# Attention stage of a macaron block on one core: the experts' rows reach x by accumulating DMAs issued from GpSimd, and VectorE's small pieces stand in another order

## The diff under test

The eight `combine` pieces of VectorE, the SBUF buffer `moe`, and the loads of `moe_rows` on the SyncE queue are gone. GpSimd issues one accumulating DMA for each chunk instead, straight into x: those of chunks 0 to 5 one after the other as soon as all the experts' rows are stored, ahead of its small memsets and its first `pow`, and those of chunks 6 and 7 behind the second rewriting of the ones in `mono`. `stats` waits for the DMA of its chunk. `mono` is split into two pieces, `powers` (five products) and `coef` (one), and several pieces of PIECES stand behind other sums.

```diff
@@ -1094,32 +1094,33 @@
 ]
 
 PIECES = [
-    {0: [("combine", 3), ("stats", 3)], 1: [("read", 2, 0), ("read", 2, 1), ("norm", 3)],
-     2: [("read", 2, 2), ("read", 2, 3), ("keep", 0, 0)], 3: [("recip", 0, 0, 0), ("recip", 0, 0, 1), ("mono", 2)]},
-    {0: [("divide", 0, 0), ("keep", 0, 1), ("read", 3, 0), ("high", 2)], 1: [("read", 3, 1), ("low", 2)],
+    {0: [("read", 2, 0), ("stats", 3)], 1: [("read", 2, 1), ("norm", 3)],
+     2: [("read", 2, 2), ("read", 2, 3), ("keep", 0, 0)],
+     3: [("recip", 0, 0, 0), ("recip", 0, 0, 1), ("powers", 2), ("coef", 2)]},
+    {0: [("read", 3, 0), ("divide", 0, 0), ("keep", 0, 1), ("high", 2)], 1: [("read", 3, 1), ("low", 2)],
      2: [("read", 3, 2), ("queries", 2)], 3: [("read", 3, 3), ("recip", 0, 1, 0), ("recip", 0, 1, 1)],
      4: [("divide", 0, 1)], 5: [("recip", 1, 0, 0)], 6: [("add", 0, 0), ("recip", 1, 0, 1)],
      7: [("divide", 1, 0), ("add", 0, 1)]},
-    {1: [("recip", 1, 1, 0)], 2: [("recip", 1, 1, 1), ("divide", 1, 1)], 3: [("mono", 3)], 4: [("high", 3)],
-     5: [("low", 3), ("queries", 3)], 6: [("add", 1, 0), ("combine", 4)], 7: [("add", 1, 1), ("recip", 2, 0, 0)],
-     8: [("recip", 2, 0, 1)], 9: [("divide", 2, 0)], 10: [("stats", 4)], 11: [("norm", 4), ("combine", 5)]},
+    {1: [("recip", 1, 1, 0)], 2: [("recip", 1, 1, 1), ("divide", 1, 1)], 3: [("powers", 3)], 4: [("coef", 3)],
+     5: [("high", 3), ("low", 3)], 6: [("add", 1, 0), ("queries", 3)], 7: [("add", 1, 1), ("recip", 2, 0, 0)],
+     8: [("recip", 2, 0, 1)], 9: [("divide", 2, 0)], 10: [("stats", 4)], 11: [("norm", 4)]},
     {1: [("read", 4, 0), ("recip", 2, 1, 0)], 2: [("read", 4, 1), ("recip", 2, 1, 1)],
-     3: [("read", 4, 2), ("divide", 2, 1), ("stats", 5)], 4: [("read", 4, 3), ("norm", 5)], 5: [("add", 2, 0), ("mono", 4)],
-     6: [("add", 2, 1), ("high", 4)], 7: [("low", 4), ("queries", 4), ("combine", 6)],
-     8: [("read", 5, 0)], 9: [("read", 5, 1), ("recip", 3, 0, 0)], 10: [("read", 5, 2), ("recip", 3, 0, 1)],
-     11: [("read", 5, 3), ("divide", 3, 0), ("stats", 6)], 12: [("mono", 5)],
-     13: [("high", 5), ("combine", 7)], 14: [("low", 5)], 15: [("queries", 5), ("norm", 6)]},
+     3: [("read", 4, 2), ("divide", 2, 1), ("stats", 5)], 4: [("read", 4, 3), ("norm", 5)],
+     5: [("add", 2, 0), ("powers", 4)], 6: [("add", 2, 1), ("coef", 4)], 7: [("high", 4), ("low", 4)],
+     8: [("read", 5, 0), ("queries", 4)], 9: [("read", 5, 1), ("recip", 3, 0, 0)], 10: [("read", 5, 2), ("recip", 3, 0, 1)],
+     11: [("read", 5, 3), ("divide", 3, 0), ("stats", 6)], 12: [("powers", 5)],
+     13: [("coef", 5), ("high", 5)], 14: [("low", 5)], 15: [("queries", 5), ("norm", 6)]},
     {0: [("recip", 3, 1, 0), ("recip", 3, 1, 1)], 1: [("read", 6, 0), ("read", 6, 1), ("divide", 3, 1)],
      2: [("read", 6, 2), ("read", 6, 3), ("keep", 4, 0)],
-     3: [("recip", 4, 0, 0), ("add", 3, 0), ("add", 3, 1), ("mono", 6)]},
-    {0: [("recip", 4, 0, 1), ("divide", 4, 0), ("keep", 4, 1)], 1: [("high", 6)], 2: [("low", 6)],
-     3: [("queries", 6), ("recip", 4, 1, 0), ("recip", 4, 1, 1)], 4: [("divide", 4, 1)],
-     5: [("stats", 7)], 6: [("add", 4, 0), ("recip", 5, 0, 0)],
+     3: [("recip", 4, 0, 0), ("add", 3, 0), ("add", 3, 1), ("powers", 6), ("coef", 6)]},
+    {0: [("recip", 4, 0, 1)], 1: [("divide", 4, 0), ("keep", 4, 1)], 2: [("high", 6)],
+     3: [("low", 6), ("recip", 4, 1, 0)], 4: [("recip", 4, 1, 1), ("queries", 6)],
+     5: [("divide", 4, 1), ("stats", 7)], 6: [("add", 4, 0), ("recip", 5, 0, 0)],
      7: [("recip", 5, 0, 1), ("divide", 5, 0), ("add", 4, 1), ("norm", 7)]},
     {1: [("read", 7, 0), ("recip", 5, 1, 0)], 2: [("read", 7, 1), ("recip", 5, 1, 1)],
-     3: [("read", 7, 2), ("divide", 5, 1)], 4: [("read", 7, 3)], 5: [("add", 5, 0), ("mono", 7), ("high", 7)],
-     6: [("add", 5, 1), ("low", 7)], 7: [("queries", 7)], 8: [("recip", 6, 0, 0)], 9: [("recip", 6, 0, 1)],
-     10: [("divide", 6, 0)]},
+     3: [("read", 7, 2), ("divide", 5, 1)], 4: [("read", 7, 3)], 5: [("add", 5, 0), ("powers", 7)],
+     6: [("add", 5, 1), ("coef", 7), ("high", 7)], 7: [("low", 7), ("queries", 7)], 8: [("recip", 6, 0, 0)],
+     9: [("recip", 6, 0, 1)], 10: [("divide", 6, 0)]},
     {1: [("recip", 6, 1, 0)], 2: [("recip", 6, 1, 1)], 3: [("divide", 6, 1)], 5: [("add", 6, 0)], 6: [("add", 6, 1)],
      9: [("recip", 7, 0, 0)], 10: [("recip", 7, 0, 1)], 11: [("divide", 7, 0)], 12: [("next_stats",)],
      14: [("next_norm",)]},
@@ -1151,7 +1152,6 @@
     V = sb("V", [P, V_RING, D])
     wvp = sb("wvp", [P, KD, NPROJ])
     bpb = sb("bpb", [P, H * DEPTH])
-    moe = sb("moe", [P, TT, D])
     stats = sb("stats", [P, TT, 6])
     var2, rstd2 = mem["var"][:, 0], mem["rstd"][:, 0]
     mv, var, rstd, y = mem["mv"][:, 0], var2[:, 0, :], rstd2[:, 0, :], mem["y"]
@@ -1161,7 +1161,6 @@
     Kf, Qf = sb("Kf", [P, TT * H, 4 * NF], F16), sb("Qf", [P, TT * H, 4 * NF], F16)
 
 
-    early_moe = {1: V[:, 4 * TT:5 * TT, :], 2: V[:, 5 * TT:6 * TT, :]}
     raw_o = V[:, 4 * TT - KD:4 * TT, :]
     S = [ps(f"S{i}", [P, 2, CH]) for i in range(NP2)]
     cx = [ps(f"cx{i}", [P, CH]) for i in range(2)]
@@ -1170,10 +1169,10 @@
 
     early_banks = (dn, misc)
 
-    s = split_sems(sems, nc, "a", "w_in zp_done combined chain var_ready rstd_ready y_ready turned yT_ready proj_done v_read z_read "
+    s = split_sems(sems, nc, "a", "w_in zp_done chain var_ready rstd_ready y_ready turned yT_ready proj_done v_read z_read "
                    "th_ready f_chain mono_used mono_one kf_ready qf_ready kT_done qT_done pv_done summed "
                    "den_done dd_ready cx_kept norm_chain divided ctx_hid ctx_ready wo_hid wo_split wo_done added")
-    moe_in = [sems.enter_context(nc.semaphore(f"a_moe_in{i}")) for i in range(3)]
+    moe_in = [sems.enter_context(nc.semaphore(f"a_moe_in{i}")) for i in range(NC)]
     s_done = [sems.enter_context(nc.semaphore(f"a_s_done{i}")) for i in range(NP2)]
     exp_done = [sems.enter_context(nc.semaphore(f"a_exp_done{i}")) for i in range(NP2)]
 
@@ -1226,21 +1225,11 @@
         return read_in[n] * 2 + 3
 
     def sync(sp):
-        def moe_chunk(n):
-            return moe_rows[n * CH:(n + 1) * CH, :].rearrange("(t p) d -> p t d", p=P)
-
-        def load_moe(n):
-            sp.wait_ge(s["combined"], 1 if n == 3 else n)
-            sp.dma_start(moe[:], moe_chunk(n)).then_inc(moe_in[0], 16)
-
         sp.wait_ge(ffn.sems["stored"], 16 * TT * NE)
-        sp.dma_start(moe[:], moe_chunk(0)).then_inc(moe_in[0], 16)
         sp.dma_start(wvp[:, :, 0:D], Wv.rearrange("(k p) n -> p k n", p=P)).then_inc(s["w_in"], 16)
         sp.dma_start(wvp[:, :, D:NPROJ], Wp.rearrange("(k p) n -> p k n", p=P)).then_inc(s["w_in"], 16)
         sp.dma_start(raw_o, Wo.rearrange("(k p) n -> p k n", p=P)).then_inc(s["w_in"], 16)
         sp.dma_start(bpb[:], whole(bp, P)).then_inc(s["w_in"], 16)
-        for n in (1, 2):
-            sp.dma_start(early_moe[n], moe_chunk(n)).then_inc(moe_in[n], 16)
 
         def turn_features(n):
             b, c = n // QC, n % QC
@@ -1260,20 +1249,19 @@
                 sp.dma_start_transpose(QT[:, c % 2, :, t * P:(t + 1) * P],
                                        Qf[:, t * H:(t + 1) * H, :].rearrange("p h f -> p (h f)")).then_inc(s["qT_done"], 16)
 
-        load_moe(3)
-        turn_features(0)
-        turn_features(1)
-        load_moe(4)
-        turn_features(2)
-        turn_features(3)
-        load_moe(5)
-        load_moe(6)
-        turn_features(4)
-        load_moe(7)
-        for n in range(5, NC):
+        for n in range(NC):
             turn_features(n)
 
     def gpsimd(pool):
+        def add_moe(n):
+
+            pool.wait_ge(ffn.sems["updated"], n + (1 if n < NC - 1 else 2))
+            nc.gpsimd.dma_start(x_all[:, n * TT:(n + 1) * TT, :],
+                                moe_rows[n * CH:(n + 1) * CH, :].rearrange("(t p) d -> p t d", p=P),
+                                accum_op=ALU.add).then_inc(moe_in[n], 16)
+
+        for n in range(NC - 2):
+            add_moe(n)
         nc.gpsimd.memset(coef[:, 0:1], sqrt(subset_coefficient(0)))
         for m in range(1, DEPTH + 1):
             i = nc.gpsimd.memset(coef[:, 2 ** (m - 1):2 ** m], sqrt(subset_coefficient(m)))
@@ -1298,6 +1286,8 @@
         one_again(0)
         power(2)
         one_again(1)
+        add_moe(NC - 2)
+        add_moe(NC - 1)
         for m in range(NS // 2):
             for what, *args in pieces.get(m, ()):
                 if what == "stats":
@@ -1561,15 +1551,8 @@
                 v.tensor_scalar(y[:, t, :], x_all[:, t, :], mv[:, t, 0:1], rstd2[:, 1, t:t + 1],
                                 ALU.subtract, ALU.mult)
 
-        def combine(n):
-            dve.wait_ge(moe_in[n if n in (1, 2) else 0], 16 * (1 if n < 3 else n - 1))
-            dve.wait_ge(ffn.sems["updated"], n + (1 if n < NC - 1 else 2))
-            rows = x_all[:, n * TT:(n + 1) * TT, :]
-            add = early_moe.get(n, moe[:])
-            v.tensor_tensor(rows, rows, add, ALU.add).then_inc(s["combined"], 1)
-
```

(19 more changed lines are left out.)

## The computation

```python
x = x + 0.5 * _L0_ffn_ref(_layernorm(x), ...)
x = x + _L0_attn_ref(_layernorm(x), Wp, bp, Wv, Wo)
x = x + 0.5 * _L0_ffn_ref(_layernorm(x), ...)
# in the feed-forward block
out = res_mlp_out * coef[:, :1] + moe_out * coef[:, 1:]
out = out + residual
# in the attention (H = 8, DEPTH = 5, T = 2048)
paths = sigmoid(x @ Wp + bp)
agree = pq * pk + (1.0 - pq) * (1.0 - pk)
sim = cumprod(agree, axis=-1).sum(axis=-1) / DEPTH
attn = softmax(where(causal_mask, -inf, sim))
return (attn @ V) @ Wo
```

## Baseline

| | |
|---|---|
| time, median of 3 runs | 1275.72 us (1274.97 to 1276.13) |
| profiled execution | 1276.76 us, span 1274.7 us |
| PE busy | 1195.0 us (94%) |
| DVE busy | 901.4 us (71%) |
| ACT busy | 686.2 us (54%) |
| POOL busy | 271.7 us (21%) |
| mean granted TensorE clock | 0.97 of full speed |

### Profiler output for the unedited kernel

One profiled execution on the slowest core, in us unless ns is written; L12 is line 12 of the kernel. 1 busy time (PEld: TensorE's weight loads), 2 busy tenths in 40 slices (PEclk: granted clock), 3 DMA queues, 4 the chain that ended last, 5 costly groups with the idle time before them and its releaser, 6 DMA issues. The chain is left out here.

```text
span 1274.7 us, 28490 instructions
## 1 busy us (share of the span) xinstructions
PE 1195.0 (94%) x11141; PEld 884.0 (69%) x11141; DVE 901.4 (71%) x1963; ACT 686.2 (54%) x998; POOL 271.7 (21%) x321
## 2 busy tenths in 40 slices
PE   7999499999999989999999999969997799999998
PEld 5888288899989844344343443348886588899987
DVE  5867048888876777887779786668762348878874
ACT  4545044554544466786867778844552244554553
POOL 3643600311212000000000000016617200322422
PEclk9999689999999999999999999979998799999999
DMA  9603203443413344040443040035006113664622
GB/s 278 192 1 108 100 18 100 157 153 120 140 49 102 67 84 68 19 84 2 84 69 62 8 68 2 2 99 124 18 17 207 50 34 117 147 150 116 151 54 50
DMA packets 144992, 110.58 MB, mean 87 GB/s; under 512 B 73132, under 2 KB 132856, under 8 KB 144888
## 3 DMA queue, kind: packets, MB, share of 16 engines
q1 hardware_dynamic: 135672, 92.27, 27.8%
q0 software_dynamic: 9216, 16.85, 5.9%
HBM read 57.59 MB, written 34.73 MB: 72 GB/s over the span
## 5 line engine op out<-in xcount | busy, mean ns | idle before, releaser
L299 ACT ACTIVATE f_h<-f_up,vecT 128x512 f32<-128x512 f32 x256 | 176.5, 689 | 433.8 <-PE f_up L288 361.3
L1501 ACT ACTIVATE a_probs<-a_S 128x1024 f32<-128x1024 f32 (+3 forms) x320 | 273.0, 900 | 69.4 <-PE a_S L1394 35.2
L309 DVE TENSOR_TENSOR f_h_lo<-f_h,f_h_hi 128x512 fp32r<-128x512 f32 x256 | 176.1, 690 | 186.0 <-ACT f_h_hi L299 146.9
L1684 DVE TENSOR_TENSOR a_probs<-a_probs 128x2048 f32<-128x2048 f32 (+2 forms) x78 | 147.5, 1891 | 42.1 <-ACT a_probs L1501 38.3
L299 ACT ACTIVATE f_h_hi<-f_up,vecT 128x512 fp32r<-128x512 f32 x256 | 174.7, 682 | 0.0
L320 PE MATMUL f_down<-f_w_hi,f_h_hi 128*128 128x256 f32 x512 | 147.8, 289 | 8.3 <-issue 7.6
L322 PE MATMUL f_down<-f_w_hi,f_h_lo 128*128 128x256 f32 x512 | 146.6, 286 | 8.5 <-issue 8.5
L321 PE MATMUL f_down<-f_w_lo,f_h_hi 128*128 128x256 f32 x512 | 146.6, 286 | 5.3 <-issue 5.2
L320 PE MATMUL f_down<-f_ew_hi,f_h_hi 128*128 128x256 f32 x512 | 143.7, 281 | 3.3 <-DVE f_h_lo L309 3.3
L1411 PE MATMUL a_cx<-a_probs,a_V 128*32 128x512 f32 (+3 forms) x1280 | 145.5, 531 | 0.4 <-DVE a_dd L1662 0.4
L321 PE MATMUL f_down<-f_ew_lo,f_h_hi 128*128 128x256 f32 x512 | 142.9, 279 | 0.0
(11 more groups left out here) (199 smaller groups left out, 2234.1 us busy)
## 6 DMA issues: line engine op xcount, KB each, us to landing
f_aT_all<-in_L_ffn_inter_w SPq DMA_DIRECT2D x32, 512.0 KB, 4.2
f_aT_all<-in_L_ffn_output_w SPq DMA_DIRECT2D x32, 512.0 KB, 5.1
slots_in<-f_zeros SPq DMA_DIRECT2D x16, 516.0 KB, 12.8
f_aT_all<-slots_in SPq DMA_DIRECT2D x16, 516.0 KB, 5.1
out<-x_all SPq DMA_DIRECT2D x9, 512.0 KB
x_all<-in_L_attn_x SPq DMA_DIRECT2D x8, 512.0 KB, 8.9
moe_rows<-f_zeros SPq DMA_DIRECT2D x8, 512.0 KB, 8.0
a_moe<-moe_rows SPq DMA_DIRECT2D x6, 512.0 KB, 4.3
```

What stands on the lines that cost most here:

```text
L299: i = self.nc.scalar.activation(to, self.up_ps[k % UP_BANKS][:], ACT.Gelu_apprx_tanh, bias=bias)
L309: nc.vector.tensor_tensor(lo, h, hi, ALU.subtract).then_inc(self.h_split, 1)
L1501: nc.scalar.activation(probs[:, q % P_RING, hp * 2:hp * 2 + 2, lo:CH], S[hp][:, :, lo:CH], ACT.Exp).then_inc(exp_done[hp], 1)
L1684: v.tensor_tensor(total, total, probs[:, (q + 1) % P_RING, :, lo:CH], ALU.add).then_inc(s["summed"], 1)
```

## Forecast, written ahead of the run

The prediction took TensorE to bound the stretch from the experts to the attention's end. It summed 1275.7 - 4 (shorter waits) + 1 (stall) = 1272.7 us, with a range of 1267 to 1285 us.

## Timing with the edit

The kernel needs nearly the same time, 0.40% more.

The changed kernel takes 1280.57 us (median of 9 runs, 1276.60 to 1283.87), the kernel before 1275.03 us beside it: a ratio of 1.0040, 95% interval 1.0027 to 1.0053. It is slower, by about 5 us.

What follows compares the result with a forecast made beforehand.

Steps and rivals of the forecast that it cites:

- TensorE bounds this stretch: From the experts to the attention's end, TensorE was said to be busy in nine tenths of nearly every slice.
- half of the 8.2 us: In the attention, removed additions and spread pieces would shorten TensorE's waits for VectorE by perhaps half, about -4 us.
- the six early DMAs: On GpSimd's queue from about 394.0 us, six issues would end near 401.7 us, before the first pow at 403.76 us.
- 1 us of stall: Allowance beside the MLP for a slower accumulation or a longer issue, +1 us.
- The first accumulation: Issued by 395 us, it would land near 400 to 402 us, just when the statistics at 401.66 us want it.
- The rival: Before the MLP, issue costs by the row: six take some 23 us, kernel ends near 1285 us; chance of slower 0.28.
- The step that failed: It placed all added work on GpSimd's queue, pricing only six DMAs beside the MLP, with 1 us of stall allowed.

## Looking back

### Why the prediction was wrong

The time was forecast to fall by 3 us, to 1272.7 us; it rose by about 5 us, to 1280.57 us. **The main cause is where the last two accumulating DMAs stand.** They are issued at 446.3 us, at the moment when the transposes of chunk 1's features need the DMA engines. The key transposes took 11.43 us to issue in place of 6.50 us, TensorE stood still for 4.75 us before the scores of chunk 1, and then ran at a granted clock of 0.50 (1.2 GHz) from 466 to 471 us. Moving these two DMAs behind the transposes of chunk 2, and nothing else, took 7.5 us off and made the kernel faster than the one before (ratio 0.9981). That shows their place as the cause. That what they share with the transposes is the DMA engines is read from the transposes' landing times and is the likely way, but no run isolates it. The Trainium skill says in "DMA: Bandwidth & Descriptors", section "SWDGE vs HWDGE vs iDMA", that DMAs issued from GpSimd and from SyncE feed different queues in each DMA engine, which serves them in turn. The trace agrees: with both at work the key transposes landed after 8.7 us at the median and not 4.6.

Point by point:

- That TensorE bounds this stretch, so that VectorE's work counts only where TensorE waits for it, was right: VectorE lost 8.6 us of work and TensorE's busy time moved by 0.6 us.
- The gain was forecast as half of the 8.2 us that TensorE waited for VectorE, -4 us. That was right in kind and too small. The waits fell from 8.2 to 0.4 us, and in the profiled executions the stretches without a new wait gained 8.8 us (3.37 us from the first scores to the end of the first group of steps, 5.46 us from the second group to the thirteenth). A short wait can cost more than itself: in the kernel before the granted clock was 0.66 from 456 to 461 us, behind a wait of 1.83 us. About half of the gain, 4.0 us, was there with the accumulating DMAs and VectorE's pieces in the old order; the new order gave the other 4.8 us.
- The forecast had the six early DMAs, at 0.96 + 0.30 us each, end before GpSimd's first pow, and they did: they took 1.33 us each. It allowed 1 us of stall. VectorE's statistics waited 0.91 us, and the stretch from the last scatter of the experts' rows to the first scores grew by 0.8 us, by up to 1.8 us in the kernels of the experiments. The first accumulation landed 8.3 us after its issue, later than the 5 to 7 us forecast. The rival, an issue whose cost grows with the rows and delays the MLP by 13 us (13.7 us by its own times of the pow), is refuted by the same 1.33 us for 512 rows. The upper end of the range, 1285 us, came from this rival, so it is luck that the measured time lies inside the range.
- The step that failed is the one that puts all that is added on GpSimd's queue and ends the sum with +1 us. It priced the issue and the landing of the early six DMAs and left out the other two and whatever shares the DMA engines with them. In its place the runs showed a cost of about 7 us between the first two groups. The code showed both before the run: the late two stand behind the second rewriting of the ones, which waits for chunk 1's low features, and the same piece of VectorE also releases the key transposes.
- A second term was missing. The new order puts chunk 7's features behind later sums, while TensorE arrives earlier. The key transposes of chunk 7 were issued 0.83 us later than before (751.47 against 750.64 us) with TensorE 2.35 us ahead, so it waited 3.40 us and again fell to a clock of 0.50. With those pieces alone in the old order the kernel took 3.3 us less. Both repairs together took 10.2 us off, to a ratio of 0.9960.

The balance in the profiled executions is 4.17 us won up to the end of the first group, 7.28 us lost in the second, 5.46 us won up to the thirteenth, and 4.97 us lost in the fourteenth: 2.62 us late. The medians differ by 5.5 us and the profiled executions by 3.3 us, since that of the kernel before lies 1.7 us above its median and that of the changed kernel 0.5 us below. The changed kernel's profiled execution was 1.63 us ahead at the last scatter of the experts' rows, where the two programs do not differ yet, so from there to the last group it lost 4.25 us and not 2.62. The last 0.7 us arise behind the attention, where the profiled executions of all eight kernels scatter by nearly 4 us (433.8 to 437.6 us from the last group's end), so nothing can be read from them.

### What to carry to other kernels

A transfer that leaves one engine's queue for another can still hold up transfers of other queues, so look at what is in flight at the moment of its release, above all transfers on which the next stage waits: here 1 MB, first needed 186 us later, was worth 7.5 us by its place alone. When work is spread behind later milestones to remove small waits, check the pieces that feed the next stage's start, since the engine in front now arrives earlier and they must as well. Where several effects of opposite sign are expected, undo them one by one: this change held gains of about 9 us and losses of about 12 us.

### What the runs showed of the hardware

- An accumulating DMA of 512 KB from HBM to SBUF took GpSimd 1.33 us to issue in a row of six and landed after 8.3 to 18.6 us (median 11.7 over the eight), where the plain load from the SyncE queue in the kernel before took 4.3 us at the median. Two in plain form took 1.65 us to issue at 446 us, two accumulating 3.00 us; they landed after 6.5 and 10.0 us at the median.
- The same wait did not always cost the same. In the changed kernel the wait of 3.40 us before chunk 7 was followed by a granted clock of 0.50 from 765 to 770 us, and groups 13 to 14 took 32.00 us. With the late two DMAs in plain form the wait was 3.50 us, the clock in that stretch 0.66, and the groups took 30.94 us. With the late two DMAs moved, a wait of 3.38 us was followed by a clock of 1.00 (755 to 765 us), and they took 29.79 us. What decided it was not found.
- One accumulating DMA beside four key and four query transposes delayed the scores behind them by 3.8 us or more, and a second one by another 1.1 to 2.1 us.
